# Attention and a Fourier feed-forward layer: the setup of the feed-forward matrix inside the first two steps, output banks of their own for the last tiles, and the reciprocal of the whole bank of denominators

### What is the reference?

```python
h0 = layernorm(x)
q, k, v = (h0 @ W.T + b for each)          # split into 16 heads
q, k = elu(q) + 1, elu(k) + 1
kv = einsum('nshd,nshm->nhmd', k, v)
z = 1.0 / einsum('nlhd,nhd->nlh', q, k.sum(axis=1) + 1e-6)
ctx = einsum('nlhd,nhmd,nlh->nlhm', q, kv, z).reshape(b, s, h)
hs = ctx @ Wd.T + bd + h0
x = x + layernorm(layernorm(hs) * gamma + beta)
y = real(ifft(fft(layernorm(x)) @ w)) + bias    # w complex, 512 x 512
out = x + layernorm(y)
```

### What does the change do?

1. The denominators are no longer turned. `denominators` leaves them as 128 rows (32 of each block of heads, every head twice) x 512 tokens; VectorE takes the reciprocal of the whole bank, ScalarE rounds it from SBUF, and one VectorE operation makes a `z_all` whose even rows are the value and whose odd rows are the low part. `spread` has 128 rows instead of 64.
2. The products for `w_m` stand between the projections of steps 0 and 1 (`step_open`), each in bank 6; VectorE, ScalarE and GpSimd have written-out lists for these steps. The loads are in another order: x, wq and wk come before wr and wi.
3. From tile 112 (`TAIL`) on, attention writes banks 4 and 5 in turn and the feed-forward product banks 6 and 0; the denominators get bank 1, and the spread reciprocals banks 2 and 3. Steps 33 to 37 have their own order on PE (`step_tail`) and lists of their own on the other engines.
4. In the steady steps the order on VectorE, ScalarE and GpSimd is changed in places: the last `finish`, `stats_x` and `moments_x` of a step move into the next one, behind `invert` or beside it.

```diff
+TAIL = NT - BT
-        den_sb = sb("den_sb", [P, D])
-        z_row = sb("z_row", [P, TPG, NH])
-        z_all = sb("z_all", [2 * HR, D], F32R)
-        spread = sb("spread", [2 * HR, C, P], F32R)
+        z_f = sb("z_f", [P, D])
+        z_hi = sb("z_hi", [P, D], F32R)
+        z_all = sb("z_all", [P, D], F32R)
+        spread = sb("spread", [P, C, P], F32R)
...
+        def h_bank(n):
+            return banks[6] if n < TAIL else banks[4 + n % 2]
+        def y_bank(n):
+            return banks[6] if n < TAIL or n % 2 == 0 else banks[0]
+        def den_bank(s):
+            return banks[1] if boundary(s) or TPG * s > TAIL else t_ps
+        def z_bank(u, s):
+            return banks[2 + u % 2] if TPG * s > TAIL else t_ps
...
-            def copy_den(s):
-                act.wait_ge(d_ps, s + 1)
-                wait(act, dt_ps, s)
-                copy(den_sb[:], (den_b if boundary(s) else t_ps)[:]).then_inc(den_ok, 1)
             def z_high(s):
-                act.wait_ge(zt_ps, s + 1)
-                wait(act, zb_done, 4 * s)
-                copy(z_all[0:NH, :], (den_b if boundary(s) else t_ps)[0:NH, :]).then_inc(zhi_ok, 1)
+                act.wait_ge(z_ok, s + 1)
+                copy(z_hi[:], z_f[:]).then_inc(zhi_ok, 1)
...
             def invert(s):
-                own_rows = (zrow_b if boundary(s) else t_ps)[:].rearrange("p (t h r) -> p t h r", t=TPG, r=REP)[:, :, :, 0]
-                dve.wait_ge(dt_ps, s + 1)
-                wait(dve, zt_ps, s)
-                dve.reciprocal(z_row[:], own_rows).then_inc(z_ok, 1)
+                dve.wait_ge(d_ps, s + 1)
+                if s == 0:
+                    dve.wait_ge(misc_ok, 2)
+                else:
+                    dve.wait_ge(zlo_ok, s)
+                dve.reciprocal(z_f[:], den_bank(s)[:]).then_inc(z_ok, 1)
             def z_low(s):
                 dve.wait_ge(zhi_ok, s + 1)
-                dve.tensor_tensor(z_all[HR:HR + NH, :], (den_b if boundary(s) else t_ps)[0:NH, :], z_all[0:NH, :],
-                                  ALU.subtract).then_inc(zlo_ok, 1)
+                wait(dve, zb_done, 4 * s)
+                dve.scalar_tensor_tensor(out=z_all[:], in0=z_hi[:], scalar=low_row, in1=z_f[:], op0=ALU.mult,
+                                         op1=ALU.add).then_inc(zlo_ok, 1)
...
             def step_inner(t):
-                stats_1(m + 4)
                 invert(s)
-                moments_1(m + 4)
+                finish(n - 5)
                 q_feature(m)
                 z_low(s)
+                stats_x(n - 3)
+                moments_x(n - 3)
                 residual(n - 2)
                 stats_h(n - 2)
                 x3t_low(n - 4)
+                stats_1(m + 4)
                 moments_h(n - 2)
+                moments_1(m + 4)
                 centre_h(n - 2)
...
                 add_x(n + 1)
-                stats_x(n + 1)
-                finish(n - 1)
-                moments_x(n + 1)
...
-            def turn_denominators(s, bank):
-                pe.wait_ge(den_ok, s + 1)
-                for t in range(TPG):
-                    mm = pe.transpose(bank[:, t * P:(t + 1) * P], den_sb[:, t * P:(t + 1) * P], ident)
-                mm.then_inc(dt_ps, 1)
-            def turn_back(s, bank):
-                pe.wait_ge(z_ok, s + 1)
-                for t in range(TPG):
-                    mm = pe.transpose(bank[0:NH, t * P:(t + 1) * P], z_row[:, t, :], ident)
-                mm.then_inc(zt_ps, 1)
...
             def attention(n):
-                    wait(pe, fin_ok, n - 2)
+                    if n < 3:
+                        wait(pe, h_ok, n)
+                    elif n < TAIL:
+                        pe.wait_ge(fin_ok, n - 2)
+                    elif n < TAIL + 2:
+                        pe.wait_ge(k_ok, NT + n - TAIL - 1)
+                    else:
+                        pe.wait_ge(h_ok, n - 1)
...
             def ffn(n):
                     pe.wait_ge(x3lo, n + 1)
-                    pe.wait_ge(h_ok, min(n + 3, NT))
+                    if n < TAIL:
+                        pe.wait_ge(h_ok, min(n + 3, TAIL))
+                    elif n == TAIL + 1:
+                        pe.wait_ge(kvf_ok, C * NB)
+                    else:
+                        pe.wait_ge(fin_ok, n - (n > TAIL))
...
+            def step_open(t):
+                m = 4 * t
+                project_q(0, t)
+                if t:
+                    dft_product(1)
+                outer_kx(m - 1)
+                project_q(1, t)
+                project_q(2, t)
+                if t:
+                    dft_product(2)
...
+                first_stage_turns(m + 7)
+                outer_kx(m + 2)
+                if t:
+                    m_product(3)
+                else:
+                    dft_product(0)
...
             def step(t):
                 project_q(0, t)
-                if inner(s):
-                    turn_denominators(s, t_ps)
                 outer_kx(m - 1)
-                if inner(s):
-                    turn_back(s, t_ps)
                 attention(n - 2)
                 if tile_ok(n - 4):
                     if inner(s):
-                        pe.wait_ge(zlo_ok, s + 1)
+                        pe.wait_ge(z_ok, s + 1)
                     turns_free(m + 4, n - 4)
                     transpose_x3(n - 4)
...
+            def step_tail(t):
+                s = t - LAG
+                n = 4 * s
+                attention(n - 2)
+                turns_free(NT, n - 4)
+                transpose_x3(n - 4)
+                ffn(n - 4)
+                if group_ok(s):
+                    spread_z(0, s)
+                    spread_z(1, s)
+                attention(n - 1)
...
+                ffn(n - 2)
+                if group_ok(s + 1):
+                    denominators(s + 1)
+                attention(n + 1)
+                if tile_ok(n - 1):
+                    turns_free(NT, n - 1)
+                    transpose_x3(n - 1)
+                ffn(n - 1)
```

More of the change, by code:

```diff
@@ L388, in _ @@
                     step_inner(t)
+            scale_h(114)
+            scale_y(112)
+            scales_x(113)
+            q_low(116)
+            scale_u(114)
+            q_low(117)
+            scale_h(115)
+            scale_y(113)
+            q_low(118)
+            scales_x(114)
+            scale_u(115)
+            scale_h(116)
+            scales_x(115)
+            scale_u(116)
+            scales_x(116)
+            scale_y(114)
+            q_low(119)
+            scale_h(117)
+            scale_y(115)
+            scale_u(117)
+            scale_h(118)
+            scales_x(117)
+            scale_y(116)
+            scale_u(118)
+            q_low(120)
+            scales_x(118)
+            scale_h(119)
+            q_low(121)
+            scale_y(117)
+            scale_u(119)
+            q_low(122)
+            scale_h(120)
+            scale_y(118)
+            scales_x(119)
+            q_low(123)
+            scale_u(120)
+            scale_h(121)
+            scale_y(119)
+            scales_x(120)
+            scale_u(121)
+            scale_h(122)
+            scale_y(120)
+            scales_x(121)
+            scale_u(122)
+            q_low(124)
+            q_low(125)
+            scales_x(122)
+            scale_h(123)
+            scale_y(121)
+            scale_u(123)
+            q_low(126)
+            scale_h(124)
+            scales_x(123)
+            scale_u(124)
+            scale_y(122)
+            q_low(127)
+            scales_x(124)
+            scale_h(125)
+            scale_y(123)
+            scale_u(125)
+            scale_h(126)
+            scales_x(125)
+            scale_y(124)
+            scale_u(126)
+            scale_h(127)
+            scales_x(126)
+            scale_u(127)
+            scale_y(125)
+            scales_x(127)
+            scale_y(126)
+            scale_y(127)
         @block.scalar
@@ L628, in step_boundary @@
                 square_y(n - 1)
-            for t in range(NG + LAG + 2):
+            make_x1f(0)
+            x1t_hi(0)
+            make_x1f(1)
+            x1t_hi(1)
+            weight_high(0)
+            make_x1f(2)
+            make_x1f(3)
+            x1t_hi(2)
+            x1t_hi(3)
+            weight_high(1)
+            relu_q(0)
+            x1_high(0)
+            exp_q(0)
+            relu_q(1)
+            make_x1f(4)
+            exp_q(1)
+            x1_high(1)
+            relu_q(2)
+            exp_q(2)
+            make_x1f(5)
+            relu_q(3)
+            exp_q(3)
+            relu_k(0)
+            x1t_hi(4)
+            exp_k(0)
+            make_x1f(6)
+            k_high(0)
+            relu_k(1)
+            exp_k(1)
+            k_high(1)
+            x1_high(2)
+            x1t_hi(5)
+            make_x1f(7)
+            relu_k(2)
+            x1t_hi(6)
+            exp_k(2)
+            k_high(2)
+            x1_high(3)
+            relu_k(3)
+            x1t_hi(7)
+            exp_k(3)
+            k_high(3)
```

(338 more changed lines are left out.)

560 lines of the change are left out of this document (344 added, 216 removed).

### What did one profiled run look like?

How to read it: one execution, slowest core, us unless ns; L and a number is a source line. 1 busy time by engine, 2 the same in 40 slices (tenths; PEclk the granted TensorE clock), 3 DMA queues, 4 the chain that set the end, 5 groups by cost and what they waited for, 6 DMA issues and landing times.

```text
span 2342.1 us, 29217 instructions
## 1 busy us (share of the span) xinstructions
PE 2189.3 (93%) x9824; PEld 1673.6 (71%) x9824; DVE 1572.4 (67%) x2775; ACT 996.9 (43%) x1783; POOL 944.0 (40%) x1799
## 2 busy tenths in 40 slices
PE   7899999999999999999999999999999999976665
PEld 3677677777777777777777777777778777754444
DVE  5443677777767777777777777777677777665554
ACT  2454444444444444444444444444444444322111
POOL 1222344444444444434444444434444444423332
PEclk9999999999999999999999999999999999997888
DMA  4101111121112111121111111111111111111110
GB/s 176 52 30 50 32 55 50 37 64 55 55 45 72 41 50 41 50 64 55 46 54 58 53 46 44 54 59 50 54 55 46 61 38 54 37 37 36 36 36 32
DMA packets 65123, 120.72 MB, mean 52 GB/s; under 512 B 6928, under 2 KB 7056, under 8 KB 64976
## 3 DMA queue, kind: packets, MB, share of 16 engines
q1 hardware_dynamic: 64976, 118.86, 15.8%
HBM read 85.28 MB, written 33.55 MB: 51 GB/s over the span
## 4 chain that ended last, share of the span: by engine, by line
PE 63%; DVE 18%; POOL 7%; issue 5%; DMA 4%; ACT 3%; SPq 0%; ACTq 0%; POOLq 0%; DVEq 0%
PE bank L1081 18%; PE bank L1083 17%; PE bank L1082 17%; DMA xa<-x_dram 3%; PE bank L1178 2%; DVE x L782 2%; DVE h L757 2%; PE bank L1093 2%; POOL veh L260 1%; DVE h L730 1%; PE bank L1201 1%; DVE bnh L737 1%; PE bank L1151 1%; DVE bnx L787 1%; DVE x_T L798 1%
## 5 line engine op out<-in xcount | busy, mean ns | idle before, releaser
L1081 PE MATMUL bank<-kvw,q_hl 128*128 128x512 f32 x512 | 224.2, 438 | 39.6 <-DVE x L804 33.4
L301 POOL TENSOR_TENSOR x_hl<-x1f,x_hl 128x512 fp32r<-128x512 f32 x128 | 165.4, 1292 | 212.8 <-ACT x_hl L393 212.8
L308 POOL TENSOR_TENSOR q_hl<-q_T,q_hl 128x512 fp32r<-128x512 f32 x128 | 165.9, 1297 | 178.7 <-ACT q_hl L393 178.7
L1081 PE MATMUL bank<-w_m,x_T 128*128 128x512 f32 x512 | 211.6, 413 | 27.7 <-DVE x_T L798 27.7
L1081 PE MATMUL bank<-x_T,w_qT 128*128 128x512 f32 x512 | 214.3, 419 | 5.5 <-DVE w_m L851 4.0
L1082 PE MATMUL bank<-kvw,q_hl 128*128 128x512 f32 x512 | 212.8, 416 | 0.0
L1083 PE MATMUL bank<-kvw,q_hl 128*128 128x512 f32 x512 | 212.7, 415 | 0.0
L1081 PE MATMUL bank<-w_kT,x_T 128*128 128x512 f32 x512 | 208.3, 407 | 1.6 <-DVE q_T L662 1.6
L1081 PE MATMUL bank<-k_hl,x_hl 128*128 128x512 f32 x512 | 208.6, 408 | 1.0 <-DVE k_hl L674 1.0
L1083 PE MATMUL bank<-w_m,x_T 128*128 128x512 f32 x512 | 204.2, 399 | 0.0
L1082 PE MATMUL bank<-w_m,x_T 128*128 128x512 f32 x512 | 203.6, 398 | 0.0
(11 more groups left out here) (129 smaller groups left out, 4993.9 us busy)
## 6 DMA issues: line engine op xcount, KB each, us to landing
xa<-x_dram SPq DMA_DIRECT2D x128, 256.0 KB, 2.8
xb<-x_dram SPq DMA_DIRECT2D x128, 256.0 KB, 2.6
out_dram<-x SPq DMA_DIRECT2D x128, 256.0 KB, 2.1
w_d<-wd_dram SPq DMA_DIRECT2D x32, 256.0 KB, 2.9
q_T<-dft_dram SPq DMA_DIRECT2D x2, 1024.0 KB, 9.7
x1f<-wr_dram SPq DMA_DIRECT2D x1, 1024.0 KB, 5.3
kx_T<-wi_dram SPq DMA_DIRECT2D x1, 1024.0 KB, 9.8
q_T<-wq_dram SPq DMA_DIRECT2D x1, 1024.0 KB, 13.9
```

The source lines that it names most:

```text
L301: pool.tensor_tensor(x1_hl[:, m % 2, 1, :], x1f[:, m % 5, :], x1_hl[:, m % 2, 0, :], ALU.subtract).then_inc(x1lo_ok, 1)
L308: pool.tensor_tensor(q_hl[:, n % 2, 1, :, :], q_T[:, s % 5, :, i * P:(i + 1) * P], q_hl[:, n % 2, 0, :, :], ALU.subtract).then_inc(qlo_ok, 1)
L1081: pe.matmul(dst, left_hi, right_hi, start=start, stop=False, **kw)
```

### How long did it take before?

| | before |
|---|---|
| measured, median of 3 (range) | 2344.48 us (2343.74 to 2347.44) |
| the profiled execution | 2343.88 us, span 2342.1 us |
| PE busy | 2189.3 us (93%) |
| DVE busy | 1572.4 us (67%) |
| ACT busy | 996.9 us (43%) |
| POOL busy | 944.0 us (40%) |
| mean granted TensorE clock | 0.979 |

### What was predicted before the run?

The prediction took TensorE as the bound from 65.4 to 2060 us and one tile's chain through a single bank as the tail's pace. 2344.5 - 35 - 75 - 2 = 2232 us, range 2185 to 2280.

### Did it help?

Change in run time: -6.3%.

The changed kernel takes 2198.11 us (median; 2197.34 to 2198.97), the kernel before 2344.78 us on the same chip: a ratio of 0.9373, 95% interval 0.9357 to 0.9389, or 146.7 us less. The profiled execution has a span of 2196.2 us at a mean granted TensorE clock of 0.988.

A forecast was written before the change was run, and what follows sets the result against it.

The forecast's parts named there:

- 35 us in the steady steps: Ahead of the tail: removing turns and their wait frees about 60 us of PE; the longer, mostly hidden reciprocal leaves 35 us.
- 75 us in the tail: Last 282 us: own banks let two tiles overlap, VectorE becomes the limit, about 207 us remain; 75 us saved.
- 2 us at the front: Opening: the matrix's products move into the first two steps, PE still does them, projections start near 18 us; 2 us saved.
- the strongest way to the other side: In-order DVE queue exposes each long reciprocal, 100 us; turns gain 10, tail 59, kernel about 2375 us; slower given 0.05.

### Why was the prediction right in the outcome and too small in the steady part?

The forecast was 2232 us, 2185 to 2280, faster; measured were 2198.1 us. It was a sum of three gains: 35 us in the steady steps, 75 us in the tail, 2 us at the front. The stages of the two profiled executions say 78.7, 66.3 and 1.5 us. The result lies 34 us below the forecast and 13 us above the lower end of the range: the direction and the tail were reasoned, but the steady part came out at over twice its forecast, and the result lies in the range by the range's width.

The main cause, with its numbers: the gain has two large parts, one in the tail and one in the steady steps. The last 16 tiles with PSUM banks and an order of their own are worth 62.6 us: the changed kernel with the old tail took 2260.7 us instead of 2198.1. In the steady steps (step 4 to 31, 1786.8 to 1708.2 us) the turns (transposes) of the denominators are gone, a product that contracted over 64 rows now has 128, and the reciprocal moved ahead of the operation that waits for a load. None of the parts does it alone. The 128-row product alone, in the kernel before, saved 18.8 us. The turns taken out with the 128-row product, in the old order, made the kernel slower, 2358.5 us; one line moved in that kernel, the reciprocal ahead of `stats_1` (VectorE's first operation on a newly loaded tile of x), brought 2287.6 us, 70.9 us less. In the changed kernel the opposite move cost 79.2 us (2277.3 us), about what the steady steps had gained; PE was idle 53.6 us longer there, and much of the rest is the lower clock that it was granted behind the longer waits (0.52 in the 3.3 us behind a wait of 2.35 us).

**Step: taking the turns out frees 60 us of PE ahead of the tail, and a 3.3 to 4.2 us reciprocal gives about 25 of them back; net 35.** This is the step that was mis-sized; it measured 78.7 us. What the turns would free was right: by the trace of before they kept PE busy for 32.7 us between steps 4 and 31, and PE waited 25.2 us there for the small reciprocal, together 57.9. Not counted was the product that now has 128 rows: 25.6 us, by the run with 64 rows put back. Together that is 83.5 us against 78.7 measured, so that the long reciprocal gave back some 5 us and not 25 (a difference of these figures, which no run isolates). The size of the reciprocal was right: 3351 ns. (512 - 64 columns took 3351 - 540 ns, 6.3 ns a column, where operations with two inputs took 280 ns for 128 columns and 678 ns for 512, 1.04 ns a column.) The Trainium skill, VectorE: DVE Perf Modes, "First, the fixed hardware budget", says that the reciprocal is an iterated divide with a repeat count of 8; the trace agrees in that a column costs more than in the other operations, six times as much. What was missed is two things:

- The 64-row products. The prediction took the product that spreads the reciprocals over the heads as unchanged. The same product over 128 rows, with zeros in the added ones, put into the kernel before, saved 18.8 us; over 64 rows in the changed kernel it cost 26.4 us. In the trace the stream of matmuls breaks on both sides of it: 1.07 us for what takes 0.70. The Trainium skill, TensorEngine Tiling (Array Packing), "Key Properties", says that a change of tiling mode drains TensorE, and under "Available Configurations" it lists tiles of 64 rows as a mode of their own. The traces fit that with 0.37 us locally, and 0.15 (before) and 0.2 us (changed) a product in the kernel's time; that the break is such a drain is an inference.
- The place in the queue. The prediction looked at what now stands behind the reciprocal (`finish`, a tile's last VectorE operation, for which the next attention product waits) and found 5 us of PE work to cover it. That held: PE waited for that `finish` 3.5 us in the whole of 300 to 2000 us. It did not look at what had stood ahead of the reciprocal before: `stats_1`, which waited for the load of x, 86.7 us in all of VectorE's time, 11.2 after. The load is issued on the queue behind a store that waits for `finish` of the step before, so the reader cannot run earlier wherever it stands; but what stands behind it can. Whoever had read the row of waits for `xa` in the trace of before would have seen 81 us of idle time between 300 and 2000 us, at the very place where some 3 us of new work per group had to go. The 33.3 us that PE waited for the small reciprocal were counted as a cost of the turns. Ahead of the tail they look like this wait seen from PE: in the step of before that was looked at (at 875 us) the small reciprocal (540 ns) starts only after `stats_1`'s wait of 3.1 us, and PE waits 0.8 us for it. That is read from the trace; no run moved the small reciprocal.

**Step: in the tail two tiles overlap and VectorE becomes the limit; 75 us.** Right in direction, somewhat large: 62.6 us by the run with the old tail. That VectorE becomes the limit did not come true: it was busy 203.2 of the last 275.7 us. What went is the wait of attention for an older tile's `finish` in the shared bank, 47.9 us with the old tail and 1.0 with the new one; what stays is the chain through the turned tile's low part, 35.0 us of PE's waits.

**Step: at the front PE has the same work to do, so only 2 us are gained.** Right, 1.5 us, though by another sum: the first projection starts at 24.8 us instead of 65.5, not near 18, since PE waits 14.9 us for the first normalised tiles, and in the next 115 us, which hold the matrix's products too, PE is busy 113.8.

**Step: the strongest way to the other side was a reciprocal exposed in full, 100 us.** It is real in the old order: the turns removed there cost 30.9 us over the kernel with the 128-row product alone, and in the changed kernel the old place of the reciprocal costs 79.2 us. In the change as made it did not happen, since the reciprocal goes first. The range, which ends at 2280 us, did not reach this case (2375 us); the prediction did not see that the new order is what keeps it away.

What stays open: how much the new place of the small reciprocal alone, with the turns kept, would have given; that wasn't tried. Nor was it taken apart what the banks and what the order of the tail give. The further 27 us between no turns with the reciprocal first (2287.6 us) and the changed kernel with the old tail (2260.7 us), 22.8 of them in steps 4 to 31, come with the rest of the change, in those steps with the rest of the new order; PE's waits for the low part of K, 14.6 us in these steps with the reciprocal first, are gone from its list there. Which of its moves gives them was not tried.

### What carries over to other kernels?

An operation that grows from 0.5 to 3.4 us is priced by the queue that it stands in: look at what it waits behind as well as at what waits behind it, and above all for an operation ahead of it that waits for a transfer. Give such a reader a later place and put the long work into the time of the load; in the kernel without turns one line moved was worth 70.9 us. Count with a wait of PE also what its clock does behind it: when the matmuls behind a wait of 2.35 us ran at the lower clock, that came on top of the wait. A small matmul is not small for PE if its rows differ from those around it: filling it up with zero rows to 128 gave 18.8 us for no other change.

### What did the runs show of the hardware?

- The reciprocal of 128 x 512 in fp32 took 3.35 us from PSUM, 6.3 ns for each further column, six times what operations with two inputs took for one more column (1.04 ns).
- A matmul with 64 rows of contraction between 128-row ones of the same type and width makes it 1.07 us instead of 0.70 from the start of the matmul ahead of it to the start of the second one behind it, though it has half of the rows.
- A transfer of 256 KB took 2.8 us from issue to landing (median). VectorE waited 3.1 us where its reader stood right behind the `finish` that the issue waited for, 86.7 us in all.
- Behind a wait of 2.35 us TensorE was granted a clock of 0.52 for 3.3 us, and matmuls of 128 x 512 started 0.43 us apart instead of 0.23.
